# A four-stage graph network on one core: the last program written out tile by tile, its rows stored straight into the output

**Profile.** One profiled execution on the slowest core, in us unless ns is written; L12 is line 12 of the kernel. 1 busy time (PEld: TensorE's weight loads), 2 busy tenths in 40 slices (PEclk: granted clock), 3 DMA queues, 4 the chain that ended last, 5 costly groups with the idle time before them and its releaser, 6 DMA issues. The chain is left out here.

```text
span 6239.5 us, 109631 instructions
## 1 busy us (share of the span) xinstructions
PE 4614.6 (74%) x26821; PEld 3669.1 (59%) x26823; DVE 3289.6 (53%) x7419; ACT 2722.0 (44%) x7490; POOL 3579.5 (57%) x3847
## 2 busy tenths in 40 slices
PE   5746666653599966888888885453388999989998
PEld 3434544442244445778787874341177888888887
DVE  7658888855666674222222224428445555555553
ACT  6522111110488832323232331342366667666665
POOL 3357777772477744777777774342455555545551
PEclk9967888876799988898888886555599999999999
DMA  3279999985366623222222223247733333333333
GB/s 115 77 212 307 306 301 308 302 283 129 113 195 195 195 90 105 56 58 58 58 56 58 57 57 34 94 135 235 205 102 106 101 103 106 105 101 103 106 103 73
DMA packets 541207, 858.43 MB, mean 138 GB/s; under 512 B 107480, under 2 KB 404584, under 8 KB 540699
## 3 DMA queue, kind: packets, MB, share of 16 engines
q0 software_dynamic: 155200, 394.25, 24.3%
q1 hardware_dynamic: 378555, 435.37, 22.0%
q10 hardware_dynamic: 7200, 26.22, 1.4%
HBM read 629.42 MB, written 238.93 MB: 139 GB/s over the span
## 5 line engine op out<-in xcount | busy, mean ns | idle before, releaser
L728 POOL DMA_INDIRECT es_got<-TAB,es_idx x1088 | 1067.0, 981 | 370.0 <-issue 316.2
L2704 POOL DMA_INDIRECT sx_got<-XN,sx_idx x833 | 801.2, 962 | 482.4 <-issue 249.3
L842 POOL DMA_INDIRECT es_got<-KV,es_idx x832 | 813.5, 978 | 279.5 <-issue 242.0
L2875 ACT ACTIVATE sx_hT<-sx_HP,se_bias,se_scale 128x128 f32<-128x128 f32 x1568 | 627.4, 453 | 455.4 <-PE sx_HP L2968 431.1
L923 PE MATMUL es_QP<-Q,es_OLT 128*128 x1664 | 562.0, 496 | 173.9 <-ACT es_OLT L882 173.9
L2759 DVE TENSOR_TENSOR sx_AGG<-sx_AGG,sx_SUMS 128x256 f32 x833 | 350.8, 421 | 511.3 <-issue 303.8
L1087 DVE COPY feats<-es_got 128x64 f32 (+1 forms) x272 | 54.8, 201 | 1048.1 <-DMA es_got<-TAB,es_idx 964.5
L923 PEld LDWEIGHTS es_QP<-Q,es_OLT 128*128 128x128 f32 x1664 | 389.9, 246 | 298.1 <-issue 233.2
L1269 PE MATMUL ev_SP<-ev_W,ev_OL 128*128 128x264 f32 x1664 | 524.4, 438 | 54.4 <-DVE AGG L1252 23.7
L2955 PE MATMUL sx_SUMS<-sx_got,sx_OL 128*128 128x256 bf16 x2499 | 370.4, 286 | 206.9 <-DVE sx_AGG L2759 146.1
L1118 PE MATMUL es_HP<-es_xT,fe_w 128*128 128x128 f32 x3200 | 507.4, 325 | 18.8 <-DMA es_xT<-XT 18.8
(11 more groups left out here) (430 smaller groups left out, 9182.3 us busy)
## 6 DMA issues: line engine op xcount, KB each, us to landing
VE<-es_got SPq DMA_DIRECT2D x208, 512.0 KB, 5.5
ev_got<-VE SPq DMA_DIRECT2D x208, 512.0 KB, 4.2
HOT<-es_OL SPq DMA_DIRECT2D x272, 128.0 KB, 2.1
ev_OL<-HOT SPq DMA_DIRECT2D x68, 512.0 KB, 3.5
YE<-es_y SPq DMA_DIRECT2D x200, 128.0 KB, 1.8
cb_y<-YE ACTq DMA_DIRECT2D x50, 512.0 KB, 5.2
es_got<-TAB,es_idx POOLq DMA_INDIRECT x1088
sx_got<-XN,sx_idx POOLq DMA_INDIRECT x833, 3.1
```

Source lines behind the costliest of these rows:

```text
L728: nc.gpsimd.indirect_dma_start(got[:, slot, k, :], None, table, bass.IndirectOffsetOnAxis(ap=idx[:, slot, k:k + 1].bitcast(u32), axis=0)). ...
L842: nc.gpsimd.indirect_dma_start(got[:, slot, k, :], None, table, bass.IndirectOffsetOnAxis(ap=idx[:, slot, k:k + 1].bitcast(u32), axis=0)). ...
L2704: nc.gpsimd.indirect_dma_start(got[:, j, :], None, table, bass.IndirectOffsetOnAxis(ap=idx[:, parity, j:j + 1].bitcast(u32), axis=0)).then ...
L2875: last = s_.activation(hT[l][:, slot, j, :], HP[l][:, j * P:(j + 1) * P], ACT.Relu, bias=se.bias[l][:, e, j:j + 1], scale=se.scale[l][:, e ...
```

**Starting point.**

| | us |
|---|---|
| median of 3 runs (6232.67 to 6277.48) | 6275.9 |
| profiled execution | 6241.31 |
| its span | 6239.5 |
| PE busy in the span | 4614.6 (74%) |
| DVE busy | 3289.6 (53%) |
| POOL busy | 3579.5 (57%) |
| PE busy from 5200 to 5300 us (in the last program) | 93.61 |
| DVE busy, same stretch | 52.82 |

**Reference program.**

```python
x = x + gnn_attention(layernorm(x), src, dst, ...)
x = x + graph_routed_experts(layernorm(x)[None], ...)[0]      # 4 experts, top 2
x = x + isomorphism(layernorm(x), edge_index, ...)
x = x + soft_experts(layernorm(x)[None], ...)[0]              # 8 experts

def isomorphism(h, edge_index, W1, b1, W2, b2, eps, gamma, beta):
    src, dst = edge_index[0], edge_index[1]
    agg = segment_sum(h[src], dst, num_segments=h.shape[0])
    z = (1.0 + eps) * h + agg
    z = relu(z @ W1 + b1) @ W2 + b2
    return relu(layernorm(z + h) * gamma + beta)

def soft_experts(x, Wr, br, W1, b1, g1, ..., W2, b2, g2, ..., Wo, bo):
    w = softmax(mean(x, axis=0) @ Wr + br)
    h = relu(bn(einsum('bfd,edh->bfeh', x, W1) + b1))
    h = relu(bn(einsum('bfeh,ehk->bfek', h, W2) + b2))
    y = einsum('bfeh,ehd->bfed', h, Wo) + bo
    return einsum('bfed,fe->bfd', y, w)
```

**Patch.** The loop of the last program is gone: its body is emitted once for each tile, with constants in place of registers for the counts that waits compare with and for addresses that followed the loop's counter. Each tile's rows go straight to the output, in two stores, the second issued after the first has landed. The last 22 rows of the tile (106 to 127) go first, to row `end`, which is `tile * 128 + 106` but at most 6250 - 22. Then the first 106 rows go to `tile * 128`. For the short tile (48) the first store writes rows 6228 to 6249, and the second writes them again with the right values. `order` gets a second half of 64 words with those `end` values. `X4` and `copy_out` are gone.

```diff
-LOOPS = 22
+WHOLE = N - (TILES - 1) * P
...
         V.tensor_copy(self.order_i[:, 0:T], placed[0:1, 2, 0:T])
+        V.tensor_scalar(self.ends[:], placed[0:1, 2, 0:T], float(P), float(WHOLE), ALU.mult, ALU.add)
...
+        V.tensor_scalar(self.order_i[:, 64:64 + T], self.ends[:], float(N - P + WHOLE), None, ALU.min)
...
-        def slots(engine, body):
-            with engine.Fori(0, LOOPS) as t:
-                for half in range(2):
-                    body(t, half, t * 2 + half)
-            for s in range(2 * LOOPS, TILES):
+        def slots(body):
+            for s in range(TILES):
                 body(s // 2, s % 2, s)
...
                 sp.wait_ge(ready, s + 1)
-                reg, tile = row_of(bass.ds(s, 1) if not isinstance(s, int) else slice(s, s + 1), f"sx_store_{tag}")
-                sp.dma_start(X_out[bass.ds(tile * P, P), :], out[:, half, :]).then_inc(stored[half], 16)
+                regs = [sp.alloc_register(f"sx_store_{tag}_{k}") for k in range(2)]
+                for k, reg in enumerate(regs):
+                    sp.load([reg], order[0:1, bass.ds(s + 64 * k, 1) if not isinstance(s, int) else slice(s + 64 * k, s + 64 * k + 1)])
+                tile = sp.snap(regs[0], donate=True, min_val=0, max_val=TILES - 1)
+                end = sp.snap(regs[1], donate=True, min_val=WHOLE, max_val=N - P + WHOLE)
+
+                sp.dma_start(X_out[bass.ds(end, P - WHOLE), :], out[WHOLE:P, half, :]).then_inc(ended[half], 16)
+                sp.wait_ge(ended[half], t * 16 + 16)
+                sp.dma_start(X_out[bass.ds(tile * P, WHOLE), :], out[0:WHOLE, half, :]).then_inc(stored[half], 16)
...
                 sp.wait_ge(stored[half], t * 16 + 16)
                 sp.sem_inc(free, 1)
...
-            links = 2 * (4 + count + 1 + 18)
-            c = Chain(dve, chain, per=links)
+            c = Chain(dve, chain)
...
-            with dve.Fori(0, LOOPS) as t:
-                c.start(t)
-                for half in range(2):
-                    body(t, half, t * 2 + half)
-                c.end()
-            c.resume(LOOPS)
-            for s in range(2 * LOOPS, TILES):
-                body(s // 2, s % 2, s)
+            slots(body)
...
-def copy_out(nc, X, out):
-    with signal(nc, "co_done") as done, nc.Block() as block:
-        @block.sync
-        def _(sp):
-            sp.dma_start(out, X[0:N, :]).then_inc(done, 16)
-            sp.wait_ge(done, 16)
...
-    X0, X1, X2, X4 = (wide(f"X{n}", ROWS, D) for n in (0, 1, 2, 4))
+    X0, X1, X2 = (wide(f"X{n}", ROWS, D) for n in (0, 1, 2))
...
-            neighbours_and_experts(nc, XN[0:N, :], X4, edges1, iso, second, c)
-        copy_out(nc, X4, out)
+            neighbours_and_experts(nc, XN[0:N, :], out, edges1, iso, second, c)
```

More of the change, by code:

```diff
@@ L128, in __init__ @@
             self.before, self.begin, self.jump, self.hop = sb("before", [P, T + 1]), sb("begin", [P, T + 1]), sb("jump", [P, T]), sb("hop", [P, T])
-            self.pos, self.pos_i, self.order_i = sb("pos", [P, B]), sb("pos_i", [P, B], i32), sb("order_i", [1, 64], i32)
+            self.pos, self.pos_i, self.order_i = sb("pos", [P, B]), sb("pos_i", [P, B], i32), sb("order_i", [1, 128], i32)
+            self.ends = sb("ends", [1, T])
             self.spread_out, self.brought = sem("spread_out"), sem("brought")
@@ L365, in ranked_table @@
         link(V.tensor_copy(placed[:, :, 0:T], self.total[:, 128:128 + 3 * 64].rearrange("p (a c) -> p a c", a=3)[:, :, 0:T]))
-        V.tensor_copy(self.order_i[:], self.iota[0:1, 0:64])
+        V.tensor_copy(self.order_i[:], self.iota[0:1, :])
         link(V.tensor_tensor_scan(before[:, 1:T + 1], placed[:, 1, 0:T], self.nul[:], 0.0, ALU.add, ALU.add))
         V.tensor_copy(self.order_i[:, 0:T], placed[0:1, 2, 0:T])
+        V.tensor_scalar(self.ends[:], placed[0:1, 2, 0:T], float(P), float(WHOLE), ALU.mult, ALU.add)
         V.tensor_tensor(self.hop[:], placed[:, 2, 1:T + 1], placed[:, 2, 0:T], ALU.subtract)
@@ L2606, in neighbours_and_experts @@
         src, lo = sb("src", [P, wide], i32), sb("lo", [P, wide])
-        pos, order = sb("pos", [1, wide], i32), sb("order", [1, 64], i32)
+        pos, order = sb("pos", [1, wide], i32), sb("order", [1, 128], i32)
         AGG = iso.AGG = sb("AGG", [P, TILES + 4, D])
@@ L2626, in neighbours_and_experts @@
         gathered = pool_dma_signals(nc, "sx", len(SIZE))
-        stored = [sem("stored0"), sem("stored1")]
+        stored, ended = [sem("stored0"), sem("stored1")], [sem("ended0"), sem("ended1")]
         gated, gate_turned, gate_sb = sem("gated"), sem("gate_turned"), sem("gate_sb")
@@ L2687, in body @@
                 sp.wait_ge(ready, s + 1)
-                reg, tile = row_of(bass.ds(s, 1) if not isinstance(s, int) else slice(s, s + 1), f"sx_store_{tag}")
-                sp.dma_start(X_out[bass.ds(tile * P, P), :], out[:, half, :]).then_inc(stored[half], 16)
+                regs = [sp.alloc_register(f"sx_store_{tag}_{k}") for k in range(2)]
[6 more added lines that the diff above has]
+                sp.dma_start(X_out[bass.ds(tile * P, WHOLE), :], out[0:WHOLE, half, :]).then_inc(stored[half], 16)
                 sp.free_register(tile.val)
+                sp.free_register(end.val)
                 sp.wait_ge(stored[half], t * 16 + 16)
                 sp.sem_inc(free, 1)
-            slots(sp, body)
+            slots(body)
         @block.gpsimd
@@ L2734, in body @@
                             gather(s + (LEAD + 1), half, g)
-            slots(pool, body)
+            slots(body)
         @block.vector
@@ L2938, in body @@
                         hide(l, u % units, u % 2)
-            slots(act, body)
+            slots(body)
         @block.tensor
@@ L3038, in body @@
                     last.then_inc(summed, 1)
-            slots(pe, body)
-def copy_out(nc, X, out):
-    with signal(nc, "co_done") as done, nc.Block() as block:
-        @block.sync
-        def _(sp):
-            sp.dma_start(out, X[0:N, :]).then_inc(done, 16)
-            sp.wait_ge(done, 16)
+            slots(body)
 def sorted_edges(nc, name, chunks):
@@ L3056, in sorted_edges @@
     return {"keys": one("keys", [1 + P * LINE + P], i32), "dst": one("dst", [P, B, P], f32), "first": one("first", [P, B], f32),
-            "tile": one("tile", [B * P], i32), "pos": one("pos", [B * P], i32), "order": one("order", [64], i32),
+            "tile": one("tile", [B * P], i32), "pos": one("pos", [B * P], i32), "order": one("order", [128], i32),
             "src": one("src", [P, B * P], i32), "lo": one("lo", [P, B * P], f32)}
```

**Forecast.** PE was taken as the limit, except where the loop goes back. 6275.9 - 111 (loop) - 21 (copy less second store) = 6144, or 6109 from the profiled 6241.3; forecast 6125 us, 6090 to 6165 for 8 times in 10.

**Outcome.** The kernel now needs 1.6% less time.

The changed kernel takes 6164.5 us (median; 6153.8 to 6173.3) against 6276.7 us (6232.7 to 6281.7) before: ratio 0.984, 95% interval 0.9802 to 0.9878. It is faster by 1.2 to 2.0%, clear of the noise and less than was forecast: 6125 us was a ratio of 0.976, outside this interval, and the upper end of the range, 6165 us, was a ratio of 0.982, which the measured 0.984 passes by a little.

The account below looks back on a forecast made before the run.

Parts of the forecast that it names:

- 21 ways back at 5.3 us give 111 us: Loop's return after each two-tile body: DVE idles 4.34 us, a pair is 5.3 us over two plain tiles; 111 us saved.
- straight code pays the stop at each of the 49 tiles: Slower case: instruction refill stops every written-out tile, 28 more stops of 5.3 us, 6403 us; slower by over 1%: 0.03.
- In earlier tiles the second store hides: Output stores before the last tile: the buffer has a whole tile's time to come free, so no cost was counted.
- The copy is 23 us on the path: Program's end: the copy from the scratch table, issued at 6216.46 with the span ending at 6239.5, goes; 23 us saved.
- the second store gives 2 back: Behind the last tile: two stores in sequence, each about 2 us, cost 2 us; net saving at the end 21 us.
- A DMA share of 0.84: Old program's tail, 114 GB/s: if it belongs to straight code, gathers come near their limit, though PE shows no wait.
- The forecast was put at 6125 us: Whole kernel: likeliest median, set between 6144 (from 6275.9) and 6109 (from profiled 6241.3), as earlier times spread by 45 us.

**Why the prediction was right in direction and too high in the gain.**

The main cause of the gain is the loop. With the 49 tiles written out and the stores left as they were, the 48 steps from the first tile's gate to the last one's took 1505.1 us in place of 1639.9. In that, PE's idle time fell by 86.7 us and its busy time by 48.1 us (granted clock 1.00 in place of 0.97). The main cause of the shortfall is the store of 106 rows, which holds up a register load of DVE: with both parts of the change those steps took 1570.4 us, 65.3 us more than with the single store of 128 rows; with the load moved ahead of the store, and both stores kept, they took 1483.6 us. Each of these is one trace.

- **PE paces the tiles except where the loop goes back, and 21 ways back at 5.3 us give 111 us: the mechanism is right, the term a little small.** Written out alone, the program gained 134.8 us, and none of the 21 DVE stops (90.8 us in all) is left. The sum took both plain tiles of a pair at 32.2 us, though one of the two that it had read took 31.3; with both, a pair is 6.1 us longer and the term 129 us. Plain written-out tiles take 31.65 us. That fits the gap ahead of an add, which fell from 1.06 to 0.90 us where counts and addresses are constants. The forecast also named only the stop: a good third of the gain is matmuls at the higher clock. The Trainium skill, Runtime: NRT & Kernel Launch, in "Instruction fetch mechanics", says that a taken branch to a page outside the current window forces a fetch, while straight code is fetched ahead; the trace agrees, with two transfers of 8 KB on an instruction queue at each of the 21 ways back, where DVE stood for 3.3 to 4.7 us, and no such stop in the written-out tiles. No run changed the fetch alone.
- **That straight code pays the stop at each of the 49 tiles was given little weight: right.** Written out with the old stores, no full tile took more than 32.05 us.
- **In earlier tiles the second store hides, since a buffer has a whole tile's time to come free: this is the step that failed.** The buffer was indeed free in time; the argument looked at who waits for the store and not at what the store gets in the way of. In most tiles the second store is issued about 2.5 us behind the first and 0.5 us ahead of the end of the gate (DVE's scaling of the experts' weights), behind which DVE loads from SBUF the position of its next sum. In 34 of 46 tiles that load was held, the gap ahead of the next add was 2.3 us in place of 0.9, PE stood for 2.0 us, and in some tiles its granted clock fell to 0.95, which made 33.0 us tiles into 34.8 us ones. The price was 65.3 us, against none in the forecast: 48.1 us of idle time of PE and 17.2 us of matmuls at the lower clock. With a single store timed to that instant the 48 steps took 1600.4 us for 106 rows, 1505.3 for 22 rows and 1516.9 for 96 rows, that is 95.3, 0.2 and 11.8 us more than 1505.1. So it is neither that there are two stores nor, mainly, how much they move. What sets the 106 rows apart is how they are moved: the store took 3.8 us at the idle end of the program, at a DMA share of 0.10, where 128 rows had taken 2.0 us.
- The reason for its slowness is the number of DMA engines. The packets of 106 rows go two at a time and end in 2 closing packets, where 22 rows have 11, and 96 and 128 rows have 16. The Trainium skill, DMA: Bandwidth & Descriptors, in "Why a DMA increments its semaphore by 16 and not by 1", gives the rule that a transfer issued from SP uses the largest number of engines up to 16 that divides the rows: 2 for 106 rows, 11 for 22, 16 for 96 and for 128. The trace agrees: the closing packets have these numbers, 0.10 of sixteen engines over 3.8 us is 1.6 engines on average, under two, and 96 rows landed in 2.5 us where 106 took 4.3. Why such a store holds DVE's load stays open. It is shown that the load is held, and behind which store; it is not shown that the two share a way into SBUF. The load does not wait for the store to land: the add behind it starts mostly 2.8 to 3.0 us after the issue, while the landing takes 3.8 us or more.
- **The copy is 23 us on the path and the second store gives 2 back, net 21 us: mis-sized.** From the last tile's store to the end it went from 25.0 to 8.5 us, a gain of 16.5. The store of 106 rows takes 3.8 us instead of the 2 assumed, and 3.2 us of closing instructions stand behind its landing, where the copy's landing had only 0.4 us behind it.
- **A DMA share of 0.84, seen in the old program's written-out tail, may belong to straight code: it doesn't.** It was 0.37 to 0.42 in three full tiles from the middle of the changed program, and 0.84 again in one stretch at its end, where the last gathers are.
- **The forecast was put at 6125 us, between 6144 (from the median before, 6275.9) and 6109 (from the profiled execution):** the median before stayed where it was (6276.7), so 19 of the 39 us between 6125 and the measured 6164.5 are this choice. The other 20 are the gain between the medians, 112 us in place of 132. Between the two profiled executions it was 87.5 us, and what lies between 87.5 and 112 is spread that this account does not explain; it made the forecast look nearer than its terms were.

Summed for the two profiled executions, where the stretch behind the last of the 48 steps is 16.0 us shorter and the one ahead of the first 2.0 us: -134.8 (loop) + 65.3 (store of 106 rows) - 18.0 = -87.5 us, the difference of their spans. The forecast had -111 + 0 - 21 = -132.

**What to carry to other kernels.**

A transfer that nobody waits for is not free: look at what is issued within 3 us behind it, register loads above all, and at the row counts into which a store is split. Choose pieces that many DMA engines can share (96 rows, with 16 closing packets, cost 11.8 us and 22 rows, with 11, cost 0.2, where 106 rows, with 2, cost 95.3), or load registers ahead of the store, into a wait that stands anyway: here that alone turned 1570.4 us into 1483.6. A loop's way back costs more than the stop in front of the body's first instruction: the 21 stops were 90.8 us, the gain was 134.8. Price it by how much longer a turn of the loop is than the same tiles written out, and look at the granted clock on both sides.

**What the runs showed of the hardware that was not expected.**

- A register load of DVE that comes about 0.5 us behind the issue of a 106-row store of SBUF ends so late that the next add starts mostly 2.8 to 3.0 us behind that issue, whether there is a loop or not. A load already under way when the store is issued is not held (gap 0.91 us, store 0.23 us behind the gate).
- A store of 106 rows of 1 KB takes 3.8 us with all else idle and 4.3 us beside the gathers; one of 96 rows takes 2.5 us beside them. The 106 rows go two at a time and end in 2 closing packets; 22 rows end in 11, and 96 and 128 rows in 16.
- Long written-out code cost nothing per tile, while a turn of the loop of two tiles, with its way back, took about 6 us more than two written-out tiles (69.6 us against twice 31.65), 4.3 us of it the stop of DVE with two instruction transfers in it.
- Behind some of PE's stops (2.0 us in the changed kernel, 4.4 us at a way back) its granted clock was lower: over the 48 steps its busy time for the same matmuls was 1451.8 us at a granted clock of 1.00, 1469.0 at 0.99, 1489.9 at 0.98 and 1499.9 at 0.97.
